# Layer 1's quantised FFN: byte conversion on GpSimd, a two-operand maximum, and the bias as the first product of the down sums

### What does this kernel compute?

```python
def quant_act_uint8(x):
    s = maximum(max(x), EPS) / 255.0
    return clip(round(x / s), 0.0, 255.0) * s, s

def quant_linear(x, w, b):
    xq, s_in = quant_act_uint8(x)
    wq, s_w = quant_weight_int8_perchannel(w)
    bq = round(b / (s_in * s_w)) * (s_in * s_w)
    return einsum('btd,fd->btf', xq, wq) + bq

h = relu(quant_linear(x, w1, b1))
ffn = quant_linear(h, w2, b2)
x = x + tanh(g_ffn[1]) * ffn(layernorm(x))
```

### What does the change do?

In the hidden stage ScalarE now writes the quantised x as bytes, and GpSimd instead of VectorE turns them into bf16 with a plain copy, the first four tiles ahead of its loop and then two in each turn of it. GpSimd's maximum with zero becomes a minimum with 3.0e38 followed by a maximum with zero in one instruction. In the down stage the bias row is no longer read back from PSUM, scaled and added to X by GpSimd. Instead four products of ones with the diagonal bias, each 512 columns wide in float32, open the four PSUM banks of the down sums. The product that spreads the scale row comes after the first block of down products, and seven filler products stand ahead of the bias products. The fillers at the end of the stage write to another bank.

```diff
--- before.py
+++ after.py
@@ -2177,7 +2177,7 @@
     PAIRS, SLOTS, HELD = FC // 2, 3, 2
     with Phase(k, "q8a") as ph:
         unit, shift = ph.sb("unit", [P, k.NC]), ph.sb("shift", [P, k.NC])
-        xq, xb = ([ph.sb(f"{n}{i}", [P, CT * D], d) for i in range(2)] for n, d in (("xq", I16), ("xb", BF16)))
+        xq, xb = ([ph.sb(f"{n}{i}", [P, CT * D], d) for i in range(2)] for n, d in (("xq", U8), ("xb", BF16)))
         xqT = [ph.sb(f"xqT{i}", [P, DH * TB], BF16) for i in range(3)]
         held = [ph.sb(f"held{i}", [P, 2 * TB]) for i in range(HELD)]
         most, more = ph.sb("most", [P, 2 * TB]), ph.sb("more", [P, 2 * TB])
@@ -2282,36 +2282,39 @@
 
             @block.gpsimd
             def _(pool):
+                def floats(n):
+
+                    pool.wait_ge(xq_ready, (n + 1) * CT)
+                    wait(pool, turned, n - 1)
+                    pool.tensor_copy(xb[n % 2][:, :], xq[n % 2][:, :]).then_inc(xb_ready, 1)
+
+                for n in range(4):
+                    floats(n)
                 for n in range(1, LAST, 2):
+                    if n + 3 < NT:
+                        floats(n + 3)
                     i = n // 2
                     pool.wait_ge(h_copied, i + 1)
                     if i:
                         wait(pool, most_ready, i - 1)
                         pool.tensor_tensor(more[:, :], held[i % HELD][:, :], most[:, :], ALU.subtract).then_inc(more_ready, 1)
+                    if n + 4 < NT:
+                        floats(n + 4)
                     if i:
                         pool.wait_ge(more_ready, i)
-                        pool.tensor_scalar(more[:, :], more[:, :], 0.0, None, ALU.max).then_inc(more_cut, 1)
+                        pool.tensor_scalar(more[:, :], more[:, :], 3.0e38, 0.0, ALU.min, ALU.max).then_inc(more_cut, 1)
                         pool.wait_ge(more_cut, i)
                         pool.tensor_tensor(most[:, :], most[:, :], more[:, :], ALU.add).then_inc(most_ready, 1)
 
             @block.vector
             def _(dve):
                 v = nc.vector
-
-                def floats(n):
-
-                    dve.wait_ge(xq_ready, (n + 1) * CT)
-                    wait(dve, turned, n - 1)
-                    v.tensor_scalar(xb[n % 2][:, :], xq[n % 2][:, :], 0.0, 255.0, ALU.max, ALU.min).then_inc(xb_ready, 1)
-
                 v.memset(k.hmax[:, :], -3.0e38).then_inc(filled, 1)
                 v.tensor_scalar(unit[:, :], k.rstd[:, 0:k.NC], k.col("x_mult"), None, ALU.mult).then_inc(unit_ready, 1)
                 dve.wait_ge(unit_ready, 1)
                 v.scalar_tensor_tensor(out=shift[:, :], in0=k.mean[:, 0:k.NC], scalar=-1.0, in1=unit[:, :], op0=ALU.mult,
                                        op1=ALU.mult).then_inc(unit_ready, 1)
                 dve.wait_ge(filled, 1)
-                floats(0)
-                floats(1)
                 for n in range(NT):
                     for p in range(PAIRS):
                         if pooled(n, p):
@@ -2323,10 +2326,6 @@
                         else:
                             dve.wait_ge(h_done, n * PAIRS + p + 1)
                         v.tensor_reduce(best[:, 2 * p:2 * p + 2, n], src, AX.X, ALU.max).then_inc(h_reduced, 1)
-                        if n == 0 and p == 0:
-                            floats(2)
-                    if n + 3 < NT:
-                        floats(n + 3)
                     if n == NT - 1:
                         dve.wait_ge(most_ready, LAST // 2 - 1)
                         v.tensor_reduce(best[:, FC - 2:FC, 1], by_unit(most[:, :]), AX.X, ALU.max).then_inc(filled, 1)
@@ -2347,19 +2346,19 @@
         part, ones, top = ph.sb("part", [P, 1]), ph.sb("ones", [P, P]), ph.sb("top", [1, 1])
         raw, whole = ph.sb("raw", [P, DH]), ph.sb("whole", [P, DH], mybir.dt.int32)
         diag = [ph.sb(f"diag{j}", [P, D]) for j in range(2)]
-        row_bias, row_scale, row_shift = rows = [ph.sb(n, [P, D]) for n in ("row_bias", "row_scale", "row_shift")]
+        row_scale = ph.sb("row_scale", [P, D])
         hq = [ph.sb(f"hq{i}", [P, OT], I16) for i in range(RING)]
         scaled = ph.sb("scaled", [P, OT])
         hb = [ph.sb(f"hb{i}", [P, OT], BF16) for i in range(FC)]
         y = [ph.sb(f"y{i}", [P, 2 * D]) for i in range(PAIRS)]
         ps_row, ps_every = ph.ps("ps_row", [P, 512]), ph.ps("ps_every", [P, 512])
-        ps = [ph.ps(f"ps{j}", [P, 512]) for j in range(2)]
+        ps_scale, ps_idle = ph.ps("ps_scale", [P, 512]), ph.ps("ps_idle", [P, 512])
         ps_d = [ph.ps(f"ps_d{i}", [P, 2 * D]) for i in range(PAIRS)]
-        step, ones_ready, loaded, part_ready, turned, top_ready, spread_, diag_ready, rows_made, copied = (ph.sem(n) for n in (
-            "dve_step", "ones_ready", "bias_loaded", "part_ready", "part_turned", "top_ready", "top_spread", "diag_ready", "rows_made", "rows_copied"))
-        beta_ready, hq_ready, scaled_ready, cut_ready, hb_ready, summed, y_ready, shift_ready, x_shifted, x_added, stat_done = (
+        step, ones_ready, loaded, part_ready, turned, top_ready, spread_, diag_ready, row_made, copied = (ph.sem(n) for n in (
+            "dve_step", "ones_ready", "bias_loaded", "part_ready", "part_turned", "top_ready", "top_spread", "diag_ready", "row_made", "row_copied"))
+        beta_ready, hq_ready, scaled_ready, cut_ready, hb_ready, summed, y_ready, x_added, stat_done = (
             ph.sem(n) for n in ("beta_ready", "hq_ready", "scaled_ready", "cut_ready", "hb_ready", "summed", "y_ready",
-                                "shift_ready", "x_shifted", "x_added", "stat_done"))
+                                "x_added", "stat_done"))
         keep = own_hidden(k)
         x_pair = lambda i: cols(k.X, i * 2 * D, 2 * D)
         twice = lambda t: t[:, :].rearrange("p (o d) -> p o d", o=1).broadcast_to([P, 2, D])
@@ -2375,21 +2374,26 @@
                 pe.wait_ge(part_ready, 1)
                 nc.tensor.matmul(ps_row[0:1, 0:P], part[:, :], k.ident[:, :], start=True, stop=True).then_inc(turned, 1)
                 pe.wait_ge(ones_ready, 1)
+                keep_busy(k, ps_idle[:, :], 1)
                 pe.wait_ge(top_ready, 1)
                 nc.tensor.matmul(ps_every[:, 0:1], ones[0:1, :], top[:, :], start=True, stop=True).then_inc(spread_, 1)
-                for j in range(2):
-                    pe.wait_ge(diag_ready, DH * (j + 1))
-                    nc.tensor.matmul(ps[j][:, 0:D], ones[:, :], diag[j][:, :], start=True, stop=True).then_inc(rows_made, 1)
+                keep_busy(k, ps_idle[:, :], 6)
+                pe.wait_ge(diag_ready, DH)
+                for b in range(PAIRS):
+                    nc.tensor.matmul(chunks(ps_d[b][:, :]), ones[:, :], twice(diag[0]), start=True, stop=False, skip_group_check=True)
                 for i, j in enumerate(ORDER):
+                    if i == 1:
+                        pe.wait_ge(diag_ready, 2 * DH)
+                        nc.tensor.matmul(ps_scale[:, 0:D], ones[:, :], diag[1][:, :], start=True, stop=True).then_inc(row_made, 1)
                     pe.wait_ge(hb_ready, i + 1)
                     for b in range(PAIRS):
                         for c in range(2):
                             t = 2 * b + c
                             mm = nc.tensor.matmul(ps_d[b][:, c * D:(c + 1) * D], hb[j][:, t * P:(t + 1) * P], w2T[:, j * D:(j + 1) * D],
-                                                  start=i == 0 and c == 0, stop=i == FC - 1 and c == 1, skip_group_check=True)
+                                                  start=False, stop=i == FC - 1 and c == 1, skip_group_check=True)
                         if i == FC - 1:
                             mm.then_inc(summed, 1)
-                keep_busy(k, ps_row[:, :], 24)
+                keep_busy(k, ps_idle[:, :], 24)
 
             @block.scalar
             def _(act):
@@ -2402,14 +2406,8 @@
 
             @block.gpsimd
             def _(pool):
-                pool.wait_ge(copied, 2)
-                pool.tensor_tensor(row_shift[:, :], row_bias[:, :], row_scale[:, :], ALU.mult).then_inc(shift_ready, 1)
-                pool.wait_ge(shift_ready, 1)
-                for b in range(PAIRS):
-                    pool.tensor_tensor(chunks(x_pair(b)), chunks(x_pair(b)), twice(row_shift), ALU.add).then_inc(x_shifted, 1)
                 for b in range(2):
                     pool.wait_ge(y_ready, b + 1)
-                    pool.wait_ge(x_shifted, b + 1)
                     pool.tensor_tensor(x_pair(b), x_pair(b), y[b][:, :], ALU.add).then_inc(x_added, 1)
 
             @block.vector
@@ -2467,22 +2465,21 @@
                 from_act(1)
                 cut_own(0, 2)
                 from_own(0, 2)
-                for j in range(2):
-                    dve.wait_ge(rows_made, j + 1)
-                    v.tensor_copy(rows[j][:, :], ps[j][:, 0:D]).then_inc(copied, 1)
                 from_act(3)
+                dve.wait_ge(row_made, 1)
+                v.tensor_copy(row_scale[:, :], ps_scale[:, 0:D]).then_inc(copied, 1)
```

(2 more changed lines are left out.)

### Where does the old version spend its time?

One profiled execution on the slowest core, in us unless ns is written; L12 is line 12 of the kernel. 1 busy time (PEld: TensorE's weight loads), 2 busy tenths in 40 slices (PEclk: granted clock), 3 DMA queues, 4 the chain that ended last, 5 costly groups with the idle time before them and its releaser, 6 DMA issues. The chain is left out here.

```text
span 1701.7 us, 26670 instructions; the slowest of 8 cores (1691.4 to 1701.7 us)
## 1 busy us (share of the span) xinstructions
PE 1415.5 (83%) x9564; PEld 939.7 (55%) x9576; DVE 1279.6 (75%) x2305; ACT 930.0 (55%) x1491; POOL 468.6 (28%) x548
## 2 busy tenths in 40 slices
PE   4698998899999979959987659996896799766698
PEld 3476777355443334428874447875344587534455
DVE  3788998699799979858768548887798855584653
ACT  3366776577487768767733534443772443266231
POOL 2567774000000000004322027877283000104100
PEclk7799999899999989979998879998897898998799
DMA  9222221334335545578957656663600000000000
GB/s 264 80 82 62 72 67 51 124 136 162 132 124 188 188 155 179 174 255 272 306 186 258 213 149 191 193 186 101 235 1 25 13 14 2 1 1 25 1 1 25
DMA packets 107011, 208.15 MB, mean 122 GB/s; under 512 B 14208, under 2 KB 51968, under 8 KB 105856
## 3 DMA queue, kind: packets, MB, share of 16 engines
q1 hardware_dynamic: 106880, 206.45, 37.8%
HBM read 132.94 MB, written 73.40 MB: 121 GB/s over the span
## 5 line engine op out<-in xcount | busy, mean ns | idle before, releaser
L1046 PE MATMUL q4b_ps_u<-X,wuT_high 128*128 128x512 f16 x384 | 114.5, 380 | 6.5 <-PEq L72 2.8
L1046 PE MATMUL q4c_ps_u<-X,wuT_high 128*128 128x512 f16 x384 | 114.2, 379 | 0.8 <-PEq L72 0.8
L1046 PE MATMUL q4a_ps_g<-X,wgT_high 128*128 128x512 f16 x384 | 114.2, 379 | 0.5 <-ACT X L1144 0.5
L265 PE MATMUL att_ps_o<-uq 128*128 128x256 f16 x384 | 55.3, 302 | 36.9 <-issue 32.5
L1596 PE MATMUL q4d_ps_d<-wdT_high,uq 128*128 128x256 f16 x384 | 66.3, 278 | 20.9 <-DVE uq L1541 20.9
L2047 ACT ACTIVATE mlstm_E<-mlstm_ps_a 128x512 f32<-128x512 f32 x96 | 57.2, 596 | 39.6 <-PE mlstm_ps_a L1985 28.7
L2114 DVE TENSOR_TENSOR mlstm_C<-mlstm_ps_qk,mlstm_E 128x512 f32<-128x512 f32 x96 | 65.4, 683 | 11.4 <-PE mlstm_ps_qk L2006 9.0
L1046 PE MATMUL q4a_ps_g<-X,wgT_low 128*128 128x512 f16 x192 | 72.8, 379 | 0.0
L1046 PE MATMUL q4b_ps_u<-X,wuT_low 128*128 128x512 f16 x192 | 72.8, 379 | 0.0
L1046 PE MATMUL q4c_ps_u<-X,wuT_low 128*128 128x512 f16 x192 | 72.8, 379 | 0.0
L1046 PEld LDWEIGHTS q4b_ps_u<-X,wuT_high 128*128 128x128 f16 x384 | 34.8, 98 | 60.3 <-DVE umax L1295 19.8
(11 more groups left out here) (691 smaller groups left out, 4539.9 us busy)
## 6 DMA issues: line engine op xcount, KB each, us to landing
units<-q4a_gate SPq DMA_DIRECT2D x24, 512.0 KB, 2.6
q4b_gate<-units SPq DMA_DIRECT2D x24, 512.0 KB, 4.4
units<-q4b_gate SPq DMA_DIRECT2D x24, 512.0 KB, 5.1
q4c_prod<-units SPq DMA_DIRECT2D x24, 512.0 KB, 4.6
units<-q4c_prod SPq DMA_DIRECT2D x24, 512.0 KB, 5.5
q4d_o<-units SPq DMA_DIRECT2D x24, 512.0 KB, 7.2
values<-q4d_vp SPq DMA_DIRECT2D x32, 260.0 KB, 4.6
mlstm_va<-values SPq DMA_DIRECT2D x32, 260.0 KB, 3.3
```

The source lines that it names most:

```text
L265: mm = nc.tensor.matmul(out[:, c * D:(c + 1) * D], act[i][:, h * S + c * P:h * S + (c + 1) * P], w[j][:, h * D:(h + 1) * D], start=h + t = ...
L1046: mm = nc.tensor.matmul(out[:, b * TB:(b + 1) * TB], weights[:, h * H0 + j * P:h * H0 + (j + 1) * P], xp[:, (part * DH + h) * TB:(part * D ...
```

### How long did it take before?

| what | value |
|---|---|
| time, median of 3 runs | 1705.52 us (1704.89 to 1714.1) |
| profiled execution: its own time | 1703.4 us |
| profiled execution: span of the slowest core | 1701.7 us |
| TensorE busy over the span | 1415.5 us, 83% |
| VectorE busy | 1279.6 us, 75% |
| ScalarE busy | 930.0 us, 55% |
| GpSimd busy | 468.6 us, 28% |
| hidden stage (q8a), from the trace | 1196.3 to 1279.3 us |
| down stage (q8b), from the trace | 1280.1 to 1304.3 us |

### What did the forecast say?

VectorE, without idle time, was taken to bound the hidden stage, TensorE the down stage's end after the change. 1705.5 - 7.3 + 0.8 + 1 = 1700.0 us, down stage about zero net; range 1695.5 to 1707.5.

### Did it help?

The edit hardly moved the run time (-0.35%).

| | before | after |
|---|---|---|
| median of 20 runs each | 1706.13 us | 1702.08 us |
| ratio after to before, 95% interval | | 0.9965 [0.9953, 0.9977] |
| span of the slowest core in the profiled execution | 1701.7 us | 1697.9 us |
| hidden stage, mean of the eight cores | 82.9 us | 78.4 us |
| down stage, mean of the eight cores | 17.2 us | 16.3 us |

A forecast was written before the change was run, and what follows sets the result against it.

The forecast's parts named there:

- exposed conversions: Hidden stage: sixteen conversions leave VectorE, 9.1 us busy, about 7 us of it exposed; entered in the sum as 7.3 us saved.
- VectorE alone as the new limit: Hidden stage, two tiles: VectorE needs about 8.0 us for seven maxima, TensorE about 7.8 us.
- drawn-out conversions in the down stage: Down stage: VectorE's drawn-out conversions, three in 3.12 us, disappear, as does GpSimd's shift of X.
- the fill: Start of the hidden stage: GpSimd makes the first conversion in 1.2 us instead of 0.4, adding 0.8 us.
- GpSimd as a near limit: Hidden stage: GpSimd needs 8.5 us for two tiles, slightly over VectorE's 8.0, hidden by the two-tile lead; 1 us charged.
- two-operand maximum of 1.2 us: GpSimd's maximum in the hidden stage: if about 1.2 us, GpSimd's two-tile work comes to 8.5 us.
- The rival: Hidden stage: maximum stays 2.77 us, GpSimd needs 10 us for two tiles, feeds TensorE late; about 1708 us, no separate chance.
- The term that was mis-sized: Down stage: four float32 bias products ahead of 64 down products, about 8 us at 1.2 GHz, 4 us at 2.4.

### Why the prediction held, and which of its terms did not

**The main cause.** The change made the kernel faster, 0.9965 [0.9953, 0.9977] or 6 us, because it took sixteen conversions from VectorE, which was busy without a gap and set the pace of layer 1's hidden stage. Two tiles went from 9.06 to 8.19 us and the stage from 82.9 to 78.4 us. With the hidden part of the change alone the stage took 78.8 us and the ratio was 0.9951 [0.9923, 0.9979]. The prediction was 1700.0 us, 5.5 less than before, all of it from this cause. The cause held; that the size came out so near is in part luck, as the terms below show.

**What was removed.** The prediction counted 7.3 us of exposed conversions (its text says about 7, its sum 7.3). About that much did leave VectorE: in the timeline before, the fourteen conversions behind the first two put off the next maximum by 7.15 us together, 0.33 us for one alone and 0.8 to 0.9 for one that was drawn out. But between the transposes of tile 3 and tile 15 the time went only from 54.0 to 49.1 us, and behind tile 15 both kernels take 15.5 us, so only 4.9 us arrived. The prediction took VectorE alone as the new limit, with seven maxima in 8.0 us; now they start 1.17 us apart instead of 1.13, which is the 8.19 us of two tiles. TensorE is counted busy for 8.13 of these, with waits of up to 0.5 us for VectorE to free a PSUM buffer. Which of the two holds the pace at 1.17 us was not separated and stays open.

**What the removed time was.** Not all of it was the conversions' work. A conversion takes VectorE 0.41 us, but in the steady part every second one took 0.90, since it stood still until GpSimd's instruction ended. With GpSimd's instructions cut to one column and all conversions left on VectorE, the stage took 80.5 us, and the stretch from tile 3 to tile 15 took 51.5 us: 2.5 us of the 4.9 was this standing still, and 2.4 came with the conversions' own time. The prediction saw drawn-out conversions in the down stage and had the mean of 0.57 us in the hidden stage, but did not separate the two parts. With only the maximum shortened, in the kernel before, the conversion met the sum 1.0 us after its start, took 1.60 us, and the stage became 3.7 us longer. By the Trainium skill, page "SBUF — State Buffer", section "Who interferes with whom", VectorE in a two-port mode and GpSimd lock each other out of a shared port pair for a whole instruction. The trace agrees: the conversion ended 0.3 us after GpSimd's instruction in both kernels, and VectorE's `tensor_reduce`, which the page says never contends on trn2, took 1.21 to 1.22 us with GpSimd busy beside it or not.

**What was given back.** The prediction put the slower first conversion on GpSimd, the fill, at 0.8 us. The transposes of tile 3 came 13.8 us after the stage's start instead of 13.4, mean of the eight cores, so in these two profiles it was 0.4. But this start differs by 2 us from core to core in either kernel, and over four kernels with the changed conversions and four with the old ones the mean is 13.6 us in both, so no run shows that the fill grew at all. Another 1 us was put down for GpSimd as a near limit and was not spent: GpSimd's turn has 7.67 us of work in 8.19, because the conversion takes 1.04 us where 1.2 had been estimated, and the maximum 1.04. The sizes erred on both sides and cancelled, which is luck: 7.3 - 0.8 - 1 = 5.5 us predicted, 4.9 - 0.4 = 4.5 us measured in this stage, and 0.9 us more came from the down stage, for which nothing had been counted.

**The price of GpSimd's maximum.** The forecast hung on a two-operand maximum of 1.2 us, with 2.77 us as the way to no gain. It took 1.04 us. The rival was sound in its mechanism and too harsh in size: with the one-operand form in the changed kernel GpSimd was the limit at 9.45 us for two tiles, the stage took 82.5 us and the ratio was 0.9989 [0.9966, 1.0011], not to be told from no change, where the prediction gave 1708 us, 2.5 more than before. Two things made it milder: the first turns are shorter, as seven of the sixteen conversions run ahead of GpSimd's first full turn (53.5 us from tile 3 to tile 15, where six turns of 9.45 would be 56.7), and the down stage kept its gain, at 16.0 us. The second operand changes nothing in the values and carries nearly the whole gain of this stage. By the Trainium skill, page "GPSIMD Engine Reference", section "4.1 Engine selection", an operation with one input runs at roughly line rate. The trace agrees for the cast and the two-operand maximum, 1.04 us for 1024 columns or 1.0 ns a column, and not for the one-operand maximum, 2.77 us for the same columns.

**The down stage.** The prediction said about zero, from -1 to +1; it gave 0.9 us, 17.2 to 16.3, inside that span but near its edge. The term that was mis-sized is the bias products. They were put at 8 us at the low clock or 4 at the high one. In the trace after, the weight loads of their eight instructions start 0.86 us apart at 1.2 GHz and 0.43 at 2.4, so by my estimate they need 6.9 or 3.4 us; the prediction had scaled up the whole 2.07 us of the shorter products, of which four times 0.43 would be 1.7. And the clock rose under way: they took 4.4 us in the mean, 4.7 on the slowest core, because seven filler products stood ahead of them and the granted clock went from 0.50 to 1.00 after 6.6 us of the stage in the mean, where before it did so after 10.2. With the fillers left out the clock rose after 9.3 us, the bias products took 5.9 us and the stage 17.6 us. So the 0.9 us hangs on the fillers: without them the stage is no shorter than before, whose code took 17.0 to 17.5 us in four kernels. The other part was read rightly: VectorE's last three conversions went from 3.12 to 1.10 us, and TensorE sets the end.

### What carries over to other kernels?

Price a VectorE conversion by what GpSimd does beside it: if some of its instances are longer than others and end shortly after a GpSimd instruction, shortening a GpSimd instruction can make them worse, and moving them off VectorE saves the wait as well. When work moves to another engine, add up that engine's whole turn with measured lengths, and compare it with the turn of every other engine; here GpSimd's 7.67 us of work in a turn of 8.19 passed and 9.45 us did not. The mean of a stage over all cores tells a change of 1 us that the total time cannot, and a stretch inside it that leaves out the fill tells 0.1 us. When a clock or a wait differs from core to core, read all eight: the one profiled core without the fillers on which the clock rose after 8.3 us stood for a mean of 9.3.

### What did the runs show that was not expected?

- GpSimd's maximum with zero on 128x1024 float32 took 2.77 us with one operation and 1.04 us with two operations in one instruction, in every instance of that size in the runs.
- Making a GpSimd instruction 1.73 us shorter lengthened two tiles from 9.06 to 9.78 us, since VectorE's conversion then waited 1.2 us behind the next one.
- Seven filler products, 3.4 us of TensorE time ahead of work that had to wait anyway (the bias products began 5.0 us after the stage's start with them and 4.6 to 4.9 without), shortened the down stage from 17.6 to 16.3 us.
